# A graph layer with linear attention and experts: small stores spread over the tiles, fills behind them, an earlier split

### Which function is being tuned?

```python
xn = _layernorm(x, axis=-1)                       # x: 6250 x 256
x = x + _L0_gnn_ref(xn, edge_index, weight, attn_l, attn_r) \
      + _L0_mix_ref(xn[None], Wqkv, bqkv, Wproj, bproj, temperature)[0]
x = x + _L0_ffn_ref(_layernorm(x)[None], gate_w, gate_b, w1, b1, w2, b2)[0]   # 8 experts, top 1

def _L0_gnn_ref(x, edge_index, weight, attn_l, attn_r):
    xt = jnp.matmul(x, weight).reshape(-1, heads, out_ch)          # 4 heads x 64
    row, col = (edge_index[0], edge_index[1])
    alpha_l = jnp.einsum('ehd,hd->eh', xt[row], attn_l)
    alpha_r = jnp.einsum('ehd,hd->eh', xt[col], attn_r)
    alpha = jax.nn.softmax(jax.nn.leaky_relu(alpha_l + alpha_r, 0.01), axis=1)
    tmp = jnp.einsum('nh,nhd->nd', alpha[:n], xt[col[:n]])
    ...

def _L0_mix_ref(x, ...):                           # 8 heads x 32, second-order linear attention
    ...
    kv_mod = jnp.einsum('bhni,bhnj,bhne->bhije', kn, kn, vN)       # sums over all nodes
    kv = jnp.einsum('bhnd,bhne->bhde', kn, vN)
    y = A * jnp.einsum('bhni,bhnj,bhije->bhne', qn, qn, kv_mod) + ...
    y_norm, y = (y[..., :1], y[..., 1:])
    y = y / y_norm
```

### Which lines change?

The store of alr goes out in 50 pieces of 125 rows, one after each store of the table. The zero fill of a step is issued after the load and the stores of that step. The selections are loaded in three transfers in steps 44 to 46 and the other weights in step 47 (before: all in step 45); the copy of the selections moves from step 47 to 48. ScalarE's and VectorE's split of pair 1's queries (high, low) and their scaling move from pair 0's step to ahead of it.

```diff
-        BRING = 45
+        BRING = 44
...
             def step(t, u, div):
+                if inside(t + 6, TILES):
+                    sp.wait_ge(s_x[u], (div(0, 2) + 3) * 16)
+                    sp.dma_start(x_all[:, t + 6, :], x_v[:, t + 6, :]).then_inc(s_x[u], 16)
+                if isinstance(t, int) and BRING <= t < BRING + 4:
+                    sp.wait_ge(s_prep, 10)
+                    sp.wait_ge(s_whi, 5)
+                    bring(sp, t - BRING)
+                if inside(t - 1, TILES):
+                    sp.wait_ge(s_xt, t)
+                    sp.dma_start(table_v[:, t - 1, :], t_st[:, 1 - u, :]).then_inc(s_tst[1 - u], 16)
+                    sp.wait_ge(s_alr, t)
+                    sp.dma_start(alr_v[:, t - 1, :], alr[:, t - 1, :]).then_inc(s_zero, 16)
                 if inside(t, FILLS_A):
                     sp.dma_start(slots[bass.ds(t * BLANK, BLANK), :].rearrange("(p i) d -> p i d", i=BI_A),
                                  blank[:]).then_inc(s_zero, 16)
-                if inside(t + 6, TILES):
-                    sp.wait_ge(s_x[u], (div(0, 2) + 3) * 16)
-                    sp.dma_start(x_all[:, t + 6, :], x_v[:, t + 6, :]).then_inc(s_x[u], 16)
-                if isinstance(t, int) and t == BRING:
-                    sp.wait_ge(s_prep, 10)
-                    sp.wait_ge(s_whi, 5)
-                    bring(sp)
-                if inside(t - 1, TILES):
-                    sp.wait_ge(s_xt, t)
-                    sp.dma_start(table_v[:, t - 1, :], t_st[:, 1 - u, :]).then_inc(s_tst[1 - u], 16)
             run(sp, 0, TILES + 1, step)
-            sp.wait_ge(s_alr, TILES)
-            sp.dma_start(alr_v, alr[:]).then_inc(s_zero, 16)
-            sp.wait_ge(s_zero, 16 * (FILLS_A + 1))
+            sp.wait_ge(s_zero, 16 * (FILLS_A + TILES))
...
-                if isinstance(t, int) and t == BRING + 2:
-                    act.wait_ge(b_src, 16)
+                if isinstance(t, int) and t == BRING + 4:
+                    act.wait_ge(b_src, 48)
...
-        def bring(sp):
+        def bring(sp, n):
 
-            sp.dma_start(sel_raw, pair_sel).then_inc(b_src, 16)
-            sp.dma_start(wproj[:], wprojT.rearrange("(g p) n -> p g n", p=128)).then_inc(b_ld, 16)
...
+            if n < 3:
+                part = slice(n * 512, (n + 1) * 512)
+                sp.dma_start(sel_raw[:, part], pair_sel[:, part]).then_inc(b_src, 16)
+            else:
+                sp.dma_start(wproj[:], wprojT.rearrange("(g p) n -> p g n", p=128)).then_inc(b_ld, 16)
...
@@ scalar_b
-                if isinstance(j, int) and j == 0:
-                    high(1, 1)
...
             act.wait_ge(s_two_s, 1)
-            act.wait_ge(s_zero, 16 * (FILLS_A + 1))
+            act.wait_ge(s_zero, 16 * (FILLS_A + TILES))
             act.activation(s_two[:], p_dp[:, 0:D], ACT.Copy).then_inc(s_two_d, 1)
+            high(1, 1)
             run(act, 0, PAIR_N + 3, step)
@@ vector_b
-                if isinstance(j, int) and j == 0:
-                    low(1, 1)
...
                 per_head(gram, g, 1 + HD, temp_p[:, 2, g:g + 1])
+            scaled(1, 1)
             dve.wait_ge(s_two_d, 1)
...
                               ALU.mult).then_inc(s_fin, 1)
+            low(1, 1)
...
                 per_head(lin, g, 1, 1.0)
-            scaled(1, 1)
             run(dve, 0, PAIR_N + 4, step)
```

More of the change, by code:

```diff
@@ L750, in gate_and_positions @@
             return 0 if inside(j - 2, PAIR_N) else 2, 4 if inside(j - 3, PAIR_N) else 2
-        def bring(sp):
-            sp.dma_start(sel_raw, pair_sel).then_inc(b_src, 16)
-            sp.dma_start(wproj[:], wprojT.rearrange("(g p) n -> p g n", p=128)).then_inc(b_ld, 16)
-            sp.dma_start(bproj_t[:], bproj.partition_broadcast(PT)).then_inc(b_ld, 16)
-            sp.dma_start(gate_t[:], gate_w.rearrange("(k p) n -> p k n", p=128)).then_inc(b_ld, 16)
-            sp.dma_start(gateb_t[:], gate_b.partition_broadcast(PT)).then_inc(b_ld, 16)
+        def bring(sp, n):
[4 more added lines that the diff above has]
+                sp.dma_start(wproj[:], wprojT.rearrange("(g p) n -> p g n", p=128)).then_inc(b_ld, 16)
+                sp.dma_start(bproj_t[:], bproj.partition_broadcast(PT)).then_inc(b_ld, 16)
+                sp.dma_start(gate_t[:], gate_w.rearrange("(k p) n -> p k n", p=128)).then_inc(b_ld, 16)
+                sp.dma_start(gateb_t[:], gate_b.partition_broadcast(PT)).then_inc(b_ld, 16)
         def sync_b(sp):
@@ L777, in gpsimd_b @@
             pool.wait_ge(s_tst[1], 16 * TILES // 2)
-            pool.wait_ge(s_zero, 16 * (FILLS_A + 1))
+            pool.wait_ge(s_zero, 16 * (FILLS_A + TILES))
             def step(j, r, div):
```

### Where does the old version spend its time?

The page is one execution under the profiler, slowest core; times in us unless marked ns, Lnnn a source line. Parts: engine busy times, 40 slices in busy tenths (PEclk is TensorE's granted clock), DMA queues, the critical chain, the costliest instruction groups (busy, mean ns, idle before and its releaser), DMA issues. The chain is left out here.

```text
span 1174.9 us, 29557 instructions
## 1 busy us (share of the span) xinstructions
PE 1084.2 (92%) x9881; PEld 837.2 (71%) x9881; DVE 849.6 (72%) x2235; ACT 727.7 (62%) x1513; POOL 617.8 (53%) x612
## 2 busy tenths in 40 slices
PE   5999999999859999999999999349999999999992
PEld 4677666666636777666676666339989998899992
DVE  5999999999636777777777777435676767777753
ACT  4665666666447767777667766136676666667662
POOL 4888888788555666666666664300124223222323
PEclk8999999999979999999999999669999999999997
DMA  4222222223211122211112114131233223332200
GB/s 118 74 73 72 72 73 72 72 72 98 40 20 28 45 49 55 52 43 51 50 49 53 42 40 149 42 98 48 70 95 90 80 72 93 95 79 72 73 15 16
DMA packets 72195, 76.43 MB, mean 65 GB/s; under 512 B 30030, under 2 KB 59343, under 8 KB 72006
## 3 DMA queue, kind: packets, MB, share of 16 engines
q1 hardware_dynamic: 44800, 55.90, 16.2%
q0 software_dynamic: 26896, 19.11, 7.0%
q10 hardware_dynamic: 432, 0.57, 0.2%
HBM read 42.29 MB, written 35.80 MB: 66 GB/s over the span
## 5 line engine op out<-in xcount | busy, mean ns | idle before, releaser
L1506 POOL DMA_INDIRECT out<-res,token x64 | 98.3, 1536 | 307.1 <-DVE res L1679 292.5
L838 ACT ACTIVATE sq<-p_sel 128x1000 f32<-128x1000 f32 x200 | 201.9, 1011 | 71.0 <-PE p_sel L959 70.6
L391 POOL TENSOR_TENSOR feat<-qk_ext 125x544 f32<-125x544 f32 x150 | 179.0, 1223 | 27.5 <-ACT qk_ext L420 27.2
L1624 DVE TENSOR_TENSOR h_lo<-h,h_hi 128x492 fp32r<-128x492 f32 x128 | 84.8, 666 | 98.2 <-ACT h_hi L1532 97.7
L1603 PE MATMUL p_o<-w_hi,h_hi 128*123 128x256 f32 x512 | 146.2, 286 | 1.2 <-DVE h_lo L1624 1.2
L1603 PE MATMUL p_o<-w_hi,h_lo 128*123 128x256 f32 x512 | 143.8, 281 | 0.0
L1603 PE MATMUL p_o<-w_lo,h_hi 128*123 128x256 f32 x512 | 143.7, 281 | 0.0
L1528 ACT ACTIVATE h<-p_h,b_now 128x492 f32<-128x492 f32 x128 | 85.1, 665 | 75.1 <-PE p_h L1580 67.3
L576 DVE TENSOR_TENSOR feat<-p_k,qk_ext 125x2176 f32<-125x2176 f32 x50 | 121.2, 2424 | 10.3 <-ACT qk_ext L420 6.1
L975 PE MATMUL p_y<-sq,coef 128*32 128x250 f32 x1600 | 106.4, 384 | 2.4 <-ACT sq L838 2.1
L552 PE MATMUL p_acc<-feat,v 125*32 125x512 f32 x800 | 105.1, 599 | 2.0 <-POOL kv L398 2.0
(11 more groups left out here) (228 smaller groups left out, 2777.4 us busy)
## 6 DMA issues: line engine op xcount, KB each, us to landing
q_all<-in_w SPq DMA_DIRECT2D x16, 1024.0 KB, 9.7
slots<-blank SPq DMA_DIRECT2D x48, 167.2 KB
slot_rows<-slots SPq DMA_DIRECT2D x16, 501.6 KB
table<-t_st SPq DMA_DIRECT2D x50, 127.0 KB
x_all<-in_x SPq DMA_DIRECT2D x50, 125.0 KB
out<-row SPq DMA_DIRECT2D x25, 250.0 KB
out<-res,token POOLq DMA_INDIRECT x64, 5.2
q_all<-in_b SPq DMA_DIRECT2D x1, 984.0 KB
```

What stands on the lines that cost most here:

```text
L391: pool.tensor_tensor(products(u, h, h + 1), held_k(u, h, h + 1), shifted_k(u, h, h + 1), ALU.mult).then_inc(s_kkp, 1)
L838: act.activation(sq[:, g, r:r + 2, 2 * h:2 * h + 2, :].rearrange("p r c n -> p r (c n)"), bank[:].rearrange("p (r n) -> p r n", r=2)[:, :, ...
L1506: pool.indirect_dma_start(out, bass.IndirectOffsetOnAxis(ap=token[:, (2 * p + b - 2) % 4, i:i + 1], axis=0), res[:, b, i, :], None, bounds ...
L1624: dve.tensor_tensor(h_lo[:, c % 4, :], h32[:, c % 4, :], h_hi[:, c % 4, :].bitcast(F32), ALU.subtract).then_inc(s_hlo, 1)
```

### How long did it take before?

| | before |
|---|---|
| median of 3 runs, us | 1177.01 (1176.48 to 1178.7) |
| the profiled execution, us | 1176.93 |
| its span in the profile, us | 1174.9 |
| PE busy over the span | 1084.2 us (92%) |
| stores of the table: first and last issue | 25.5 and 312.7 us |
| ScalarE waits for stores of the table (for t_st), 25 to 60 us | none among the rows |
| the same, 100 to 270 us | 20.1 us in 25 waits |
| the same, 270 to 308 us | 6.1 us in 5 waits, longest 2.7 |
| queue q1, 100 to 270 us | 9911 packets, 12.33 MB, 22.6% of 16 engines |
| store of alr_table | x1, 97.7 KB, 6250 rows of 16 bytes |
| matmul of s_two (L1005), first start | 332.4 us |
| second PE step of pair 1's queries (L1035), start | 340.24 us, 3.0 us idle before it |
| granted clock, mean | 0.965 |

### Faster or slower?

The kernel now needs 0.57% more time.

The changed kernel is slower: 1183.9 us (median of 11 runs, 1180.01 to 1187.1) against 1176.92 us (11 runs, 1175.75 to 1179.0), a ratio of 1.0057 with a 95% interval of 1.0044 to 1.0069. The profiled execution took 1184.95 us, its span is 1183.1 us against 1174.9.

What follows compares the result with a forecast made beforehand. It took the first-to-second-stage chain and the first stage's pace through fifty tiles, with SyncE's queue looking full, to set the end: 1177 - 16 + 8 = 1169 us, with 1156 to 1191 us in 8 of 10 cases.

Steps and rivals of the forecast that it cites:

- Both forces that it named: Gains of 16 us, mostly at the handover between first and second stage, against 8 us of load on the SyncE queue.
- The cost was put at 8 us: First stage: a fourth transfer per tile in SyncE's queue, 13 us at most on some 38 tiles, counted as 8 us.
- The gains were put at 16 us: Handover wait 9 us; earlier gathers, earlier query split and warm TensorE restart 6 us; shorter burst of selections 1 us.
- 125 of them are at least 0.35 us: First stage: 125 pieces of a small store, at the single store's pace of 6250 pieces in about 17.6 us.
- it looks full: SyncE's queue in the first stage: table store, fill and load per tile, 1.37, 1.63 and 2.06 us, hardly a gap.
- Moving the fill behind load and store changes ... nothing: First-stage tiles: the fill's place changes only by one turn of the same cycle, counted as nothing.
- 7.3 of the 9: Handover: ScalarE idles 9.43 us for the one store; stored tile by tile, 9 us was taken off.
- 6 us were counted: Behind the handover: gathers about 15 us sooner, pair 1's queries split in idle time, TensorE restarting warm; together 6 us.
- 1 us was counted: Shorter burst of selections, estimated to gain 1 us.
- The other side as named: Each small store costs the full queue about 0.8 us; 38 tiles lose 30 us, kernel 1191 us; slower given 0.30.
- the 0.2 us a tile that was counted: First stage: the 8 us counted for small stores, over some 38 tiles in which SyncE's queue is full.

### Why was the prediction wrong?

It forecast 1169 us and a faster kernel; the kernel took 1183.9 us. That lies inside the range it gave, 1156 to 1191 us, but on the other side of the kernel before. Both forces that it named were there. The cost was put at 8 us. Measured, the last table store was issued 18.9 us later than in the kernel before, and 22.1 us later than in the kernel that has all of the change but the small stores. The gains were put at 16 us and were 10.7: 7.3 between the stages, 2.7 in the second and 0.7 behind it, where nothing was changed. Below, a tile is one of the fifty steps of the first stage, and its time is the mean over the 40 of them that form the loop.

**The main cause.** The fifty small stores, each 125 pieces of 16 bytes, go into a path of transfers that is already full, because the zero fills of the experts' slots, stored from 82 partitions, lie long on a small part of the engines. With the small stores taken out and the rest of the change kept, the kernel took 1170.54 us, 13.4 less. With the small stores kept and only the fills cut otherwise, so that they come from 80 partitions and not from 82, it took 1159.21 us, 24.7 less, and a tile came every 5.77 us in place of 6.41. With the fills cut so and the one store put back, a tile took 5.77 us too: there the small stores cost the first stage nothing. The total bytes and the order were kept, so it was how the fills lay on the path that made it full.

Within a tile of the kernel before, the transfers' mean share of the sixteen engines rests at 0.14 for more than 2 us, at 48 GB/s, which fits two engines of sixteen. With the fills from 80 partitions there is a burst with nine tenths busy in its place. By the rule for k in the Trainium skill ("DMA: Bandwidth & Descriptors", "Why a DMA increments its semaphore by 16 and not by 1") 82 partitions give two engines, 125 give five and 80 give sixteen. That it was these few engines, shared by fills, loads and stores, that were full is read from the shares and that rule; the views have no row for a single engine.

**The step that failed is the size of the cost: "125 of them are at least 0.35 us; on some 38 tiles in which the queue is full that is 13 us at most if nothing absorbs it, and I count 8 us".** The 0.35 us is the pace of the one store: 6250 pieces in 17.6 us. It was called a lower bound for one small store and then used as the top of the sum. And the one store had more of the engines than a small store has. These are windows of the kernel before; the last two columns are the share of the sixteen engines and GB/s:

```profile
315.00:320.00 5.00, 3.99 (x62) 2.50 (x63) 1.89 (x10) 2.48 (x4) 0.75 (x1) 1.00 0.57 16
320.00:325.00 5.00, 4.76 (x41) 3.87 (x38) 1.70 (x7) 1.18 (x2) 0.00 (x0) 1.00 0.59 7
```

With 0.43 in the next 5 us that is some 8.5 engines at once. It is more than the 0.31 of five engines, so for this store, which covers 50 tiles at once, the 125 partitions alone don't tell the number of engines. What a small store costs in a full path was measured: a tile took 0.50 us more than in the kernel before (6.41 - 5.91), 0.58 more than with all of the change but the small stores (5.83), and 0.68 more with the small stores alone (6.59 - 5.91). That is some 20 to 26 us over the loop, and nothing absorbed it: TensorE was busy 229.1 of the 230 us from 40 to 270 us before the change, and 215.2 after it.

Where these 0.5 to 0.7 us come from is explained in part only. From the one store's pace, 8.5 x 17.6 / 6250 = 0.024 us of one engine per piece, 25 pieces on each of five engines would be 0.60 us a tile, by an estimate. But with the small stores on a queue of their own, 3301 packets took 1.2% of 16 engines' 170 us, 10 ns each: 0.25 us a tile by the same division. So the agreement of the 0.60 us is not to be relied on, and the rest of the cost stays open.

**The reading "it looks full", of SyncE's queue.** That something was full was right: SyncE was issuing with hardly a gap and ScalarE waited 20.1 us for table stores in 170 us. That it was SyncE's queue was wrong. With the small stores issued by ScalarE on a queue of its own, a tile still took 6.46 us and the kernel 1196.07 us. The Trainium skill ("DMA: Bandwidth & Descriptors", "Issuing engines are not separate DMA queues") says that transfers started by different engines run on the same sixteen and interleave, and the run agrees. Nor was it a latency that buffers hide: with four buffers for the table's rows ScalarE's waits fell from 53.7 to 10.6 us, VectorE waited for the loads of x instead, and a tile took 6.59 us (the kernel 1186.61).

**"Moving the fill behind load and store changes ... nothing": wrong, by some us.** All of the change but the small stores made a tile 0.08 us shorter and the first stage 3.2 us; with the small stores in both, the order of the change gave 6.41 us a tile and the old order 6.59. The kernels took 1183.9 and 1202.2 us, which holds the rest of the change too. The fills' position is the same in a cycle that repeats; at the start there is one fill fewer ahead of the loads. Whether that is the reason was not tried.

**The gains, put at 16 us.** The waits went as forecast: ScalarE's for the store of the left attention numbers fell from 9.43 us to 0.41, and from the last table store to the first matmul of s_two it is 12.4 us against 19.7, so 7.3 of the 9. For the earlier gathers, the earlier split of the queries and the warmer clock 6 us were counted. The second stage, from the first to the last matmul of s_two, became 2.7 us shorter. It did so also in the kernel with one store at the end (388.4 us against 391.3), where gathers start as late as ever, so it needn't be from the gathers. Nor is it shown to be from the earlier split, which wasn't tried alone: in one profiled execution each, the kernels with it took 384.3 to 391.1 us for this part, the two without it 391.3 and 391.6. Kernels that differ only in the first stage differ there by more than 2.7 us. The granted clock behind the handover was 0.77 and 0.66 in two stretches of 3 us and then 1.00, against 0.50 in two stretches of 5 us before; what that gave was not measured by itself. For the selections in three transfers 1 us was counted, and they gave no more than 0.8 (39.6 us against 40.4 from the loop's end to the last table store; 40.4 again in the kernel with one store).

**The other side as named** was a cost of 0.8 us per small store in a full queue and 1191 us. It had the mechanism right but for the place, and the measured 0.50 to 0.68 us lie between it and the 0.2 us a tile that was counted.

### What carries over to other kernels?

A mean share of 22% does not say that transfers have room: look at the share within one cycle of the loop, and where it rests for long at one or three tenths, ask on how many engines each transfer runs, and try another number of partitions; here 80 in place of 82 took 24.7 us off. The signs that the path was full were that SyncE's issue instructions grew from 0.3 to 2 us, and that giving one reader of it more buffers made another wait. Moving work off the end of a stage into its loop is free only if the resource it uses has slack in the loop, and its price there can't be taken from the wall time that it took when alone: here that gave 0.35 us a tile, and 0.50 to 0.68 were measured. A time that two kernels share in one profiled execution each is no proof of a cause when others with the same code differ by more.

### What did the runs show of the hardware?

- A fill of 164 rows of 1044 bytes from 82 partitions shows as a stretch at about 0.14 of sixteen engines and 48 GB/s; 160 such rows from 80 partitions as a burst at 0.9 and up to 292 GB/s. The whole kernel gained 24.7 us from that.
- The same 125 x 16 bytes a tile stored in 125 pieces of 16 bytes cost 0.58 us of the loop's tile, and stored in 250 pieces of 8 bytes 2.91 us more. The runs do not tell why.
- 6250 pieces of 16 bytes in one store took 17.6 us at a share of 0.43 to 0.59. The same pieces in fifty small stores took 10 ns of an engine each, on a queue of their own.
- Where the transfers have slack, the small stores cost nothing: the last tiles came every 5.2 us with them and every 5.3 without, and with the fills spread the loop's tile took 5.77 us with and without them.
